# Two quarters of a weight split on GpSimd, moved from the next query block's first steps to step 8 of their own

### What does this kernel compute?

```python
x = x + jnp.tanh(g_xattn[0]) * _L0_xattn_ref(_layernorm(x, axis=-1), ctx_1024, ctx_1024, ...)
x = x + jnp.tanh(g_ffn[0]) * _L0_ffn_ref(_layernorm(x, axis=-1), ...)
x = x + jnp.tanh(g_xattn[1]) * _L1_xattn_ref(_layernorm(x, axis=-1), ctx_1024, ctx_1024, ...)
x = x + jnp.tanh(g_ffn[1]) * _L1_ffn_ref(_layernorm(x, axis=-1), ...)

# one attention
attn = jnp.einsum('bhqd,bhkd->bhqk', q, k) * SCALE
attn = jax.nn.softmax(attn, axis=-1)
x = jnp.einsum('bhqk,bhkd->bhqd', attn, v)
# second feed-forward, each expert e
h = jnp.einsum('bsh,mh->bsm', x, W1[e]) + b1[e]
y = jnp.einsum('bsm,hm->bsh', jax.nn.gelu(h, approximate=False), W2[e]) + b2[e]
```

### Which lines change?

The list of steps at which GpSimd takes quarters gets quarters 2 and 3 at step 8, and the call that took them in the next block goes. The number of subtractions stays the same. In step 8 `late_lo` stands behind the `x_lo` of step 7 and ahead of the P residual of step 9. The last block of an attention, whose four quarters follow the blocks, isn't touched.

```diff
-    "pool": {"c": 4, "rsqrt": 4, "bias": 5, "x": 7, "late": {6: (0, 1)}, "behind": {1: 2, 2: 3}, "lo": (0, 1, 2, 3, 5, 7, 9)},
+    "pool": {"c": 4, "rsqrt": 4, "bias": 5, "x": 7, "late": {6: (0, 1), 8: (2, 3)}, "lo": (0, 1, 2, 3, 5, 7, 9)},
...
                     if i < NG - 1:
                         for q in at["late"].get(n, ()):
                             late_lo(gi, q)
-                    if i and n in at["behind"]:
-                        late_lo(gi - 1, at["behind"][n])
                     for job in (extra or {}).get((par, n), ()):
                         job()
```

### What does the profiler show before the change?

The page is one execution under the profiler, slowest core; times in us unless marked ns, Lnnn a source line. Parts: engine busy times, 40 slices in busy tenths (PEclk is TensorE's granted clock), DMA queues, the critical chain, the costliest instruction groups (busy, mean ns, idle before and its releaser), DMA issues.

```text
span 1182.8 us, 28458 instructions
## 1 busy us (share of the span) xinstructions
PE 1010.4 (85%) x9367; PEld 734.6 (62%) x9428; DVE 857.7 (73%) x1938; ACT 602.0 (51%) x1132; POOL 664.3 (56%) x614
## 2 busy tenths in 40 slices
PE   5787888768889887888887555999999999999997
PEld 3344555444545453455554444788888888888886
DVE  5787889786888787788777865666666666666664
ACT  2565565547999976666665450332332332332331
POOL 2477777866877645777778202254454454454444
PEclk8898999998999999999999755999999999999999
DMA  9011111104112110111121592122222232322331
GB/s 310 16 37 37 37 37 37 59 24 137 63 47 68 38 42 1 37 55 56 54 88 57 168 327 67 33 40 44 48 43 45 48 45 45 54 41 45 50 39 19
DMA packets 55965, 75.00 MB, mean 63 GB/s; under 512 B 11154, under 2 KB 44308, under 8 KB 55764
## 3 DMA queue, kind: packets, MB, share of 16 engines
q1 hardware_dynamic: 40724, 54.53, 14.2%
q0 software_dynamic: 15168, 19.50, 10.2%
HBM read 48.70 MB, written 27.13 MB: 64 GB/s over the span
## 4 chain that ended last, share of the span: by engine, by line
PE 52%; DVE 21%; ACT 12%; issue 6%; POOL 6%; DMA 2%; SPq 0%; another core or an unknown queue 0%; POOLq 0%; ACTq 0%; DVEq 0%
PE ps L904 18%; PE ps L918 17%; DVE WE L1312 5%; DVE area L1386 4%; ACT WE L1101 2%; ACT WE L1087 2%; ACT WE L1095 2%; POOL area L1919 2%; PE ps L620 2%; DVE WE L1291 2%; PE ps L546 2%; PE ps L892 2%; PE ps L601 1%; DVE WE L1327 1%; ACT area L1105 1%
## 5 line engine op out<-in xcount | busy, mean ns | idle before, releaser
L1178 ACT ACTIVATE X<-ps,b1t 128x256 f32<-128x256 f32 x312 | 130.7, 470 | 329.8 <-PE ps L904 329.8
L2055 POOL DMA_INDIRECT out<-area x78 | 124.7, 1599 | 206.9 <-issue 187.9
L904 PE MATMUL ps<-area,WE 128*128 128x256 f16 x1872 | 216.7, 276 | 5.2 <-DVE area L1772 3.4
L918 PE MATMUL ps<-WE,X 128*128 x1872 | 210.6, 273 | 0.0
L904 PEld LDWEIGHTS ps<-area,WE 128*128 x1872 | 183.5, 99 | 35.2 <-issue 10.6
L918 PEld LDWEIGHTS ps<-WE,X 128*128 128x128 f16 x1872 | 181.6, 98 | 20.3
L1919 POOL TENSOR_TENSOR area<-WE,area 128x512 f16<-128x512 f32 (+1 forms) x112 | 134.9, 1205 | 78.3 <-ACT WE L988 78.2
L985 ACT ACTIVATE area<-ps 128x512 f16<-128x512 f32 (+1 forms) x160 | 96.6, 604 | 103.7 <-remote 66.9
L2047 POOL DMA_INDIRECT area<-rows,area x82 | 83.5, 1019 | 90.6 <-DVE area L1761 55.8
L1312 DVE TENSOR_REDUCE WE<-ps 128x8 bf16<-128x616 f32 x128 | 101.4, 795 | 38.5 <-PE ps L546 38.2
L1791 DVE TENSOR_TENSOR X<-X 128x512 f16<-128x512 f32 x156 | 108.0, 692 | 5.4
(11 more groups left out here) (238 smaller groups left out, 1934.0 us busy)
## 6 DMA issues: line engine op xcount, KB each, us to landing
area<-ew SPq DMA_DIRECT2D x24, 512.0 KB, 3.8
WE<-late SPq DMA_DIRECT2D x16, 512.0 KB, 6.8
WE<-ew SPq DMA_DIRECT2D x8, 512.0 KB, 4.5
late<-WE SPq DMA_DIRECT2D x8, 512.0 KB, 3.0
late<-area SPq DMA_DIRECT2D x8, 512.0 KB, 2.8
out<-X SPq DMA_DIRECT2D x8, 512.0 KB, 4.3
rows<-area SPq DMA_DIRECT2D x8, 512.0 KB, 4.0
X<-x SPq DMA_DIRECT2D x3, 1024.0 KB, 11.3
```

What stands on the lines that cost most here:

```text
L904: last = T.matmul(ps[:, H1 + q, (m % 2) * ST:(m % 2 + 1) * ST], lw, xsT[:, par, w, c, :], start=n == 0, stop=n == 5)
L918: last = T.matmul(ps[:, YB2[s_], 0:D], hid[:, par, w, m * ST + s_ * P:m * ST + (s_ + 1) * P], rw, start=n == 0, stop=n == 3 * MC - 1)
L1178: last = A.activation(gel[:, q, v * ST:(v + 1) * ST], ps[:, 1 + q, v * ST:(v + 1) * ST], ACT.Gelu, bias=b1t[:, bass.ds(e * MC + 2 * q + v, ...
L2055: G.indirect_dma_start(out, bass.IndirectOffsetOnAxis(ap=scatter_now[:, par, s_:s_ + 1], axis=0), yb[:, par, s_, :], None, bounds_check=B ...
```

### How fast was the old version?

| | us |
|---|---|
| median of 3 runs | 1184.64 (1182.59 to 1185.23) |
| profiled execution, own time | 1184.64 |
| profiled execution, span | 1182.8 |
| PE busy | 1010.4 (85%) |
| DVE busy | 857.7 (73%) |
| POOL busy | 664.3 (56%) |
| ACT busy | 602.0 (51%) |

### What did the forecast say?

No engine is full in the two attention stages; a chain hopping between TensorE, VectorE, ScalarE and GpSimd bounds them. Costs of 15.8 us less gains of 6.3 us add 9.5 us to 1184.6 us: 1194 us, range 1187 to 1200 us.

### Faster or slower?

The kernel now needs 0.9% more time.

| | before | after |
|---|---|---|
| median, us | 1184.93 (1182.59 to 1185.56, 4 runs) | 1195.18 (1193.00 to 1197.20, 4 runs) |
| ratio | | 1.009, 95% interval 1.0067 to 1.0112 |
| profiled execution, own time / span, us | 1184.64 / 1182.8 | 1189.8 / 1187.9 |

The kernel became slower, by 10.2 us in the medians (0.9%).

What follows compares the result with a forecast made beforehand.

Steps and rivals of the forecast that it cites:

- The cost of a block end: At step 8 of 12 block ends the moved quarters delay the step 9 residual; about 1.1 us each, 13.2 us.
- the idle 1.93 us: GpSimd's idle time ahead of the x residual, which the moved work follows, so it can't be filled.
- TensorE's room: Slack of TensorE before the step 9 values, about 0.2 us of the 1.3 us delay, as scores wait for ScalarE.
- The cost of the end of block 6: Two ends of block 6, GpSimd full of bias additions and no x residual: 1.3 us slower each.
- The gain at the block starts: Blocks 1 to 4 of each attention: one quarter leaves the chain ahead of the step 2 residual, 8 x 0.63 = 5.0 us.
- The gain in the last block: Last block of the second attention: chain lies in GpSimd with both quarters on it, 1.3 us gained.
- The sum: Block ends cost 15.8 us, less 6.3 us gained: 9.5 us slower, 1194 us.
- The way to the other side: Step 9 residual shrinks from 1.61 us, TensorE's room is 0.49 us, 6.3 us gain remains: 1178 us; faster 0.05.

### Why was the prediction right?

The main cause is the place of the two quarters ahead of the P residual of step 9, for which TensorE was already waiting. That makes each end of a block about 0.92 us longer and the end of block 6 about 1.3 us, 13.6 us in all if the four ends that the periods don't isolate (blocks 0 to 2 of the first attention, block 0 of the second) cost the same, and the emptied block starts give back 6 to 7 us. Two runs show the two parts. With the two quarters added at the end and the starts left as they were, the kernel took 1199.25 us, 15.4 us more than before. With the quarters one place further on, behind that residual, it took 1181.14 us, 2.1 us less than before, where the changed kernel takes 8 to 10 us more. Two subtractions of 0.66 us each, moved by one place in GpSimd's order, are worth 10 to 12 us.

Point by point:

- **The cost of a block end, forecast 1.1 us for each of 12.** The direction and the mechanism held: GpSimd goes from the x residual straight into the next residual, and the idle 1.93 us lies ahead of it. The size measured is 0.92 us, the difference of the block periods with and without the quarters there, nearly the same in every steady block of both attentions. Two subtractions put the residual's end back by 1.25 us within its block, close to the forecast 1.3 us, but the next block's start came closer: from the end of the step 9 residual to the start of the next step 1 residual it is 4.83 us instead of 5.16 us. TensorE's room was 0.33 us and not 0.2 us.
- **The cost of the end of block 6, forecast 1.3 us in each attention.** It was 1.37 and 1.23 us.
- **The gain at the block starts, forecast 8 x 0.63 us for blocks 1 to 4.** The quarter ahead of the step 2 residual was on the chain as said. Taken as the block's period in the kernel before less that with the quarters one place further on, where the block end costs nothing, the sizes differ by block: 0.92 us in blocks 3 and 4 of the first attention, 0.65, 0.64, 0.39 and 0.80 us in blocks 1 to 4 of the second, 0.18 and 0 us in the two blocks 5, for which nothing was forecast. For blocks 1 and 2 of the first attention, where the kernel before held stretches at the lower clock, the kernel with the quarters added at the end is longer than the changed one by 0.29 and 0.93 us. The 0.92 us of blocks 3 and 4 are the forecast quarter and something more: VectorE's residual of step 6 started 0.63 us earlier after the step 1 residual and took 0.68 us instead of 0.97 us, another 0.29 us, and the normalization behind it started 0.90 us earlier.
- **The gain in the last block, forecast 1.3 us in the second attention.** This step missed: from the step 1 residual to the last residual block 7 became 0.56 us shorter there, and 0.35 us in the first attention, for which nothing was forecast. The chain of waits ran through both quarters, but with them gone ScalarE's exponentials ended last (GpSimd waits 1.49 us for them in the changed kernel), a wait that the forecast put at nothing.
- **The sum.** Forecast 15.8 - 6.3 = 9.5 us. Put together from the periods, the waits come to 13.6 us (12 x 0.92 + 1.37 + 1.23) less 6.6 us (the gains above added up), 7.0 us. The measured 10.2 us in one series and 8.0 us in another lie 1 to 3 us above that. So that 1194 us is near the measured 1195.18 us is partly luck: this remainder, which wasn't forecast, stood in for a cost put 2 us too high.
- **The remainder.** Part of it lies outside what the change touches. In the two profiles of the changed kernel the attentions, each from its first step 1 residual to its last residual, are together 5.9 and 4.2 us longer than before, and the rest of the kernel takes 764.9 and 768.9 us, against 765.7 us before. The attentions grew by less than the 7.0 us since block 1 of the first is 1.9 us shorter, with a stretch at 1.2 GHz gone from it. The changed kernel's executions have a mean granted clock of 0.945 to 0.947, those of before 0.949 to 0.950, and its longer executions have the lower clocks (1197.2 us at 0.942, 1189.8 us at 0.949). But with matmuls put into the wait the mean clock was back at 0.950 and the kernel still took 1194.12 us, and with the quarters one place further on it was 0.948 in a kernel faster than before. How much of the remainder is clock stays open.
- **The way to the other side, 1178 us.** Half of its condition came: the step 9 residual shrank from 1.61 to 1.15 us. But the quarters grew by the same, from 1.29 to 1.75 us for two, as they now stood beside VectorE's residual of step 8, and the step 9 residual didn't end earlier for it.

Why the idle 1.93 us couldn't simply be filled either is a finding of its own. With the quarters ahead of the x residual the kernel took 1188.92 us, 5 us more than before. VectorE's four normalization instructions took 2.23 us instead of 1.53 us beside them, and the x residual waits for their result. The Trainium skill, SBUF — State Buffer, "Who interferes with whom", says that VectorE's tensor_scalar in a mode that uses both of its ports, and a VectorE instruction with two SBUF inputs beside a GpSimd instruction that reads SBUF, contend for one shared pair of ports, and that this pair is an exclusive lock. The traces agree with that. In the normalization the tensor_scalar instructions grew by 0.70 us in all beside two quarters. VectorE's subtraction of step 8 started 0.54 us behind the x residual and ran until 0.54 us behind its end, 2.13 us in all, and during its last 0.6 us the next GpSimd instruction made little headway, whichever it was. With the quarters behind the step 9 residual, eight such tensor_scalar instructions at the end of the first attention took 10.5 us instead of 7.6 us, and TensorE waited 5.52 us instead of 2.59 us for what follows them; that is one of two places at which that kernel lost part of its gain. That a lock on a port is the cause, no run here shows.

### What carries over to other kernels?

Before moving off-path work to a "free" step, follow the engine's own order from its last idle time to the next result that somebody waits for: work placed between the two costs nearly its full length, and the same work one instruction later can cost nothing in most blocks. Check what the neighbour engine does in the gap too, since idle time of GpSimd is no gain once the work put into it slows VectorE and somebody waits for VectorE. A block period read start to start at one instruction resolves a tenth of a microsecond where whole runs of the kernel differ by six.

### What did the runs show of the hardware?

- A GpSimd subtraction of 104x512 took 1.15 us, or 1.61 us where it started beside a VectorE subtraction with two SBUF inputs; two of 128x256 took 1.29 us, or 1.75 us. The extra 0.46 us fell to whichever stood first, and changed nothing in the sum.
- A VectorE subtraction of 104x512 took 2.44 us where it started 0.45 us behind the start of a GpSimd addition of 2.35 us, and 0.76 us in the kernel before, where it started first; there the GpSimd addition took 2.80 us. A VectorE tensor_scalar of 128x256 took 0.40 us where GpSimd was idle and 2.45 us beside a GpSimd addition of 2.40 us.
- TensorE's granted clock fell to 1.2 GHz for 3 to 4 us at the same places in two profiles of the kernel before. At the first of them it fell behind idle times of 2.43 and 2.16 us in two kernels and stayed full behind 2.44 and 2.17 us in two others, so the length of the last idle time alone doesn't tell. Block 1 took 29.51 us with the fall and 27.64 us without it in the changed kernel.
